# Statistics for all nodes at once, norms on ScalarE, and products beside the first gathers, ahead of layers 2 and 3 of a graph network

## What was changed

Both stages lose the two-part buffer. Three arrays for all nodes (`h_all`, `hn_all`, `msg_all`) and the statistics lie in `acc`, which is free there. VectorE takes mean and variance with one `bn_stats` and one `bn_aggr` per block (25 of each), then adds epsilon, takes the reciprocal of ScalarE's root and makes a shift once for all 25 blocks. ScalarE applies scale, shift and ReLU in one activation per block (Identity in place of ReLU for the second norm of n3). POOL's gates on `stage_free` ahead of L2A and L3 are gone. In n3 the loop is unrolled, all table parts are made before any product is added, and SP no longer waits for one part before it issues the next. The root term `s2` and the degree factors move to the start of L2F.

```
@@ SP @@
-                sp.dma_start(table_rows(t_h2, i), hs2[i % 2]).then_inc(ph("n2_table"), 16)
+                sp.dma_start(table_rows(t_h2, i), h_all[:, i * CB:(i + 1) * CB, :]).then_inc(ph("n2_table"), 16)
...
-            node_table("n3", t_h3, vs)
+            for i in range(CH):
+                sp.wait_ge(ph("node_filled"), FILLED["n3"] + i + 1)
+                sp.dma_start(table_rows(t_h3, i), msg_all[:, i * CB:(i + 1) * CB, :]).then_inc(ph("n3_table"), 16)
@@ POOL @@
             gate(ph("n2_table"), 16 * CH)
-            gate(ph("stage_free"), FREE["n2"])
             gathers("L2A", 1, t_h2, F, ring)
...
             gate(ph("n3_table"), 16 * CH)
-            gate(ph("stage_free"), FREE["n3"])
             gathers("L3", 1, t_h3, F, ring)
@@ DVE @@
+            def statistics(stage, wait=None):
+                for b in range(NB):
+                    if wait is not None:
+                        dve.wait_ge(ph("node_normed"), wait + b + 1)
+                    flow.did(V.bn_stats(bst[:, b, :], (x if wait is None else h_all)[:, b, :]))
+                dve.wait_ge(ph("flow"), flow.start + flow.n)
+                for b in range(NB):
+                    flow.did(V.bn_aggr(mean_var[:, b, :], bst[:, b, :]))
+                dve.wait_ge(ph("flow"), flow.start + flow.n)
+                link(V.tensor_scalar(dev, mean_var[:, :, 1], 1e-5, None, ALU.add))
+                dve.sem_inc(ph("node_var"), 1)
+                dve.wait_ge(ph("node_root"), ROOTS["n2"] + VARS[stage] + 1)
+                link(V.reciprocal(inv, dev))
+                link(V.scalar_tensor_tensor(shift, mean_var[:, :, 0], -1.0, inv, ALU.mult, ALU.mult))
+                dve.sem_inc(ph("node_scale"), 1)
...
-            norm_n2(0)
+            statistics("n2")
             for i in range(CH):
-                if i + 1 < CH:
-                    norm_n2(i + 1)
                 keep_n2(i)
...
             softmax(2, 1, 2, False)
+            link(V.tensor_scalar(sums[:, :, 3], deg[0][:, :], 1.0, None, ALU.max))
+            V.tensor_scalar(deg[1][:, :], deg[1][:, :], 1.0, None, ALU.max).then_inc(ph("deg_ready"), 1)
             dve.wait_ge(ph("sm_back"), 6)
...
+            link(V.tensor_tensor(x[:, :, :], x[:, :, :], s2, ALU.add))
+            dve.wait_ge(ph("deg_root"), 1)
+            link(V.reciprocal(sums[:, :, 2], sums[:, :, 1]))
+            link(V.reciprocal(sums[:, :, 3], sums[:, :, 0]))
             each_half(dve, mix)
...
+            statistics("n3")
+            statistics("n3b", NORMED["n3"])
+            for i in range(CH):
+                part = slice(i * CB, (i + 1) * CB)
+                dve.wait_ge(ph("node_normed"), NORMED["n3b"] + (i + 1) * CB)
+                link(V.tensor_tensor(hn_all[:, part, :], hn_all[:, part, :], rows3[:, 0:1, :].to_broadcast([P, CB, F]), ALU.mult))
+                link(V.tensor_tensor(hn_all[:, part, :], hn_all[:, part, :], rows3[:, 1:2, :].to_broadcast([P, CB, F]), ALU.add))
+                dve.sem_inc(ph("n3_hn"), 1)
+                link(V.tensor_tensor(msg_all[:, part, :], hn_all[:, part, :], bc(sums[:, part, 2], F), ALU.mult))
                 dve.sem_inc(ph("node_filled"), 1)
@@ ACT @@
+            def norm(stage, i, to, what, x_):
+                for b in range(i * CB, (i + 1) * CB):
+                    A.activation(to[:, b, :], x_[:, b, :], what, bias=shift[:, b:b + 1], scale=inv[:, b:b + 1]).then_inc(ph("node_normed"), 1)
+            def keep_h2(i):
+                act.wait_ge(ph("node_normed"), NORMED["n2"] + (i + 1) * CB)
+                act.sem_inc(ph("node_filled"), 1)
                 act.wait_ge(ph("node_turned"), TURNED["n2"] + i + 2)
                 A.activation(h2T[:, i * CN:(i + 1) * CN], psf[:, 0:CN], ACT.Copy).then_inc(ph("node_hT"), 1)
+            root("n2")
+            norm("n2", 0, h_all, ACT.Relu, x)
+            for i in range(CH):
+                if i + 1 < CH:
+                    norm("n2", i + 1, h_all, ACT.Relu, x)
+                keep_h2(i)
@@ PE, n2 @@
+            turn_h("n2", 0, h_all)
             for i in range(CH):
                 pe.wait_ge(ph("node_hT"), HT["n2"] + i + 1)
+                if i + 1 < CH:
+                    turn_h("n2", i + 1, h_all)
                 if i:
                     pe.wait_ge(ph("n2_evac"), i * (CB + 1))
```

More of the change, by code:

```diff
@@ L222, in gnn_stack @@
         vs = carve(2560, [CB, F])
-        hs2 = [hs, vs]
+        h_all, hn_all, msg_all = (accf[:, n * NP:(n + 1) * NP].rearrange("p (b f) -> p b f", f=F) for n in range(3))
+        bst = view(accf, 3 * NP, [NB, 6])
+        mean_var = view(accf, 3 * NP + 160, [NB, 2])
+        dev, inv, shift = (accf[:, 3 * NP + 224 + 32 * n:3 * NP + 224 + 32 * n + NB] for n in range(3))
         st = sb("st", [P, 64])
@@ L310, in gnn_stack @@
         N1 = NLN + 3
-        N2 = NLN
         N2B = 3 * CB
-        N3 = 2 * NLN + 4
         DONE, at_ = {}, 0
-        for stage, per in (("n0", NLN), ("n1", N1), ("n2", N2), ("n2b", N2B), ("n3", N3), ("n4", 2)):
+        for stage, per in (("n0", NLN), ("n1", N1), ("n2b", N2B), ("n4", 2)):
             DONE[stage] = at_
@@ L1341, in _ @@
-                s.end()
+                link(V.tensor_tensor(x[:, part, :], x[:, part, :],
+                                     psf[:, 1024:1024 + CN].rearrange("p (b f) -> p b f", f=F), ALU.add))
+                dve.sem_inc(ph("n3_added"), 1)
             link(V.memset(zero_b, 0.0))
@@ L1460, in _, with root @@
             each_half(act, exp_l1c)
-            for i in range(CH):
-                act.wait_ge(ph("node_dve"), DONE["n2"] + i * N2 + VAR)
-                A.activation(st[:, 32:32 + CB], st[:, 24:24 + CB], ACT.Sqrt).then_inc(ph("node_root"), 1)
+            def root(stage):
+                act.wait_ge(ph("node_var"), VARS[stage] + 1)
+                A.activation(dev, dev, ACT.Sqrt).then_inc(ph("node_root"), 1)
+                act.wait_ge(ph("node_scale"), VARS[stage] + 1)
+            def norm(stage, i, to, what, x_):
[4 more added lines that the diff above has]
+                act.sem_inc(ph("node_filled"), 1)
                 act.wait_ge(ph("node_turned"), TURNED["n2"] + i + 2)
                 A.activation(h2T[:, i * CN:(i + 1) * CN], psf[:, 0:CN], ACT.Copy).then_inc(ph("node_hT"), 1)
+            root("n2")
+            norm("n2", 0, h_all, ACT.Relu, x)
+            for i in range(CH):
+                if i + 1 < CH:
+                    norm("n2", i + 1, h_all, ACT.Relu, x)
+                keep_h2(i)
             def sum_heads(i, h):
@@ L1525, in _ @@
             each_half(act, scale_l2f)
-            act.wait_ge(ph("deg_ready"), 1)
-            A.activation(sums[:, :, 1], sums[:, :, 3], ACT.Sqrt)
-            A.activation(sums[:, :, 0], deg[1][:, :], ACT.Sqrt).then_inc(ph("deg_root"), 1)
-            with act.Fori(0, CH) as i:
-                for n in (0, 1):
-                    act.wait_ge(ph("node_dve"), DONE["n3"] + i * (2 * NLN + 4) + n * NLN + VAR)
-                    A.activation(st[:, 32:32 + CB], st[:, 24:24 + CB], ACT.Sqrt).then_inc(ph("node_root"), 1)
+            root("n3")
+            for i in range(CH):
+                norm("n3", i, h_all, ACT.Relu, x)
+            root("n3b")
+            for i in range(CH):
+                norm("n3b", i, hn_all, ACT.Identity, h_all)
+            for i in range(CH):
                 act.wait_ge(ph("node_turned"), TURNED["n3"] + i + 2)
-                act.wait_ge(ph("node_mm"), MM["n3"] + i)
-                A.activation(hT, psf[:, 0:CN], ACT.Copy).then_inc(ph("node_hT"), 1)
+                A.activation(h2T[:, i * CN:(i + 1) * CN], psf[:, 0:CN], ACT.Copy).then_inc(ph("node_hT"), 1)
             with act.Fori(0, CH) as i:
@@ L1939, in _ @@
             open_sums(7, False).then_inc(ph("closed"), 1)
-            with pe.Fori(0, CH) as i:
-                pe.wait_ge(ph("node_dve"), DONE["n3"] + i * (2 * NLN + 4) + 2 * NLN + 1)
-                transposes().then_inc(ph("node_turned"), 1)
-                pe.wait_ge(ph("node_hT"), HT["n3"] + i + 1)
-                by_block(w3T[:, 0, :]).then_inc(ph("node_mm"), 1)
+            for i in range(CH):
+                pe.wait_ge(ph("n3_hn"), i + 1)
+                turn_h("n3b", i, hn_all)
+                pe.wait_ge(ph("node_hT"), HT["n3b"] + i + 1)
+                if i:
+                    pe.wait_ge(ph("n3_added"), i)
+                by_block(w3T[:, 0, :], h2T[:, i * CN:(i + 1) * CN]).then_inc(ph("node_mm"), 1)
             pe.wait_ge(ph("sums_zero"), 4)
```

63 lines of the change are left out of this document (18 added, 45 removed).

## The program it belongs to

```
h = relu(layernorm(x));  x = x + L0(h)        # two weighted segment sums
h = relu(layernorm(x));  x = x + L1(h)        # attention, 4 heads
h = relu(layernorm(x));  x = x + L2(h)        # q.k per edge, softmax, weighted sums; twice
h = relu(layernorm(x));  x = x + L3(h)
# L3: hn = layernorm(h) * gamma + beta
#     message = segment_sum((hn / sqrt(deg_out))[src], dst) / sqrt(deg_in)
#     return [hn, message] @ W.T + b
```

## The kernel as it stood

| what | us |
|---|---|
| median of 3 runs | 6306.6 |
| the profiled execution, its own time | 6324.2 |
| its span | 6322.4 |
| POOL busy | 4311.9 |
| VectorE busy | 3196.4 |
| TensorE busy | 3112.5 |
| ScalarE busy | 1013.7 |

### One profiled run, no edit

The page is one execution under the profiler, slowest core; times in us unless marked ns, Lnnn a source line. Parts: engine busy times, 40 slices in busy tenths (PEclk is TensorE's granted clock), DMA queues, the critical chain, the costliest instruction groups (busy, mean ns, idle before and its releaser), DMA issues.

```text
span 6322.4 us, 75370 instructions
## 1 busy us (share of the span) xinstructions
PE 3112.5 (49%) x16552; PEld 2140.9 (34%) x16561; DVE 3196.4 (51%) x6381; ACT 1013.7 (16%) x3725; POOL 4311.9 (68%) x4783
## 2 busy tenths in 40 slices
PE   3434345433335702444777557779766633323333
PEld 2333344423325602443333222224333333322333
DVE  8888322232235842333788888881366653352111
ACT  1121000000000000000355446660000022210000
POOL 1787777767777776776577747750477677736774
PEclk9999999955555555665999879999766655555666
DMA  2212111221123503333222311120344433321222
GB/s 55 62 24 66 41 48 48 47 27 26 26 16 75 110 1 69 79 80 65 65 77 76 74 31 47 47 38 25 93 127 128 110 94 97 98 54 43 51 51 42
DMA packets 238933, 384.52 MB, mean 61 GB/s; under 512 B 98245, under 2 KB 124338, under 8 KB 238770
## 3 DMA queue, kind: packets, MB, share of 16 engines
q0 software_dynamic: 146208, 263.16, 18.9%
q1 hardware_dynamic: 92666, 120.69, 7.2%
HBM read 363.52 MB, written 20.04 MB: 61 GB/s over the span
## 4 chain that ended last, share of the span: by engine, by line
POOL 48%; issue 28%; DVE 11%; PE 7%; DMA 2%; DVEq 1%; POOLq 1%; ACT 0%; SPq 0%; ACTq 0%; PEldq 0%
POOL work L614 36%; POOL rec_by_dst L575 6%; POOL rec_by_src L575 4%; DVE acc L1214 3%; PE ps L1866 2%; PE ps L1899 1%; POOL idx_slot L609 1%; PE ps L1901 1%; PE ps L1694 1%; DVE work L1218 1%; DVE work L715 1%; DVEq L368 1%; DVE work L761 1%; PE ps L1686 0%; DMA work<-t_v,idx_slot 0%
## 5 line engine op out<-in xcount | busy, mean ns | idle before, releaser
L614 POOL DMA_INDIRECT work<-t_v,idx_slot x1248 | 1270.7, 1018 | 366.3 <-issue 332.0
L614 POOL DMA_INDIRECT work<-t_h,idx_slot x1248 | 1217.6, 976 | 442.3 <-issue 324.6
L1629 PE MATMUL ps<-work 128*128 128x128 f32 (+1 forms) x2496 | 659.5, 447 | 718.7 <-DMA work<-t_v,idx_slot 369.2
L1629 PEld LDWEIGHTS ps<-work 128*128 128x128 f32 x2496 | 588.3, 331 | 766.6 <-issue 742.7
L817 DVE TENSOR_TENSOR work<-rec_d,iota_f 128x1024 f32<-128x1024 f32 (+1 forms) x208 | 255.1, 1227 | 649.6 <-PE ps L1629 457.9
L817 DVE TENSOR_TENSOR work<-rec_s,iota_f 128x1024 bf16<-128x1024 f32 x104 | 127.4, 1225 | 804.0 <-PE ps L1629 803.4
L1866 PE MATMUL ps<-work 128*128 128x512 f32 x832 | 436.1, 674 | 155.6 <-DVE work L1218 137.6
L575 POOL DMA_INDIRECT rec_by_src<-sc_rec_s,sc_idx x400 | 427.7, 1069 | 115.5 <-issue 106.3
L614 POOL DMA_INDIRECT work<-t_xl,idx_slot x416 | 413.9, 995 | 120.1 <-issue 111.0
L614 POOL DMA_INDIRECT work<-t_k,idx_slot x416 | 402.8, 968 | 120.1 <-issue 111.0
L575 POOL DMA_INDIRECT rec_by_dst<-sc_rec_d,sc_idx x400 | 403.5, 1009 | 115.5 <-issue 106.7
(11 more groups left out here) (379 smaller groups left out, 5995.1 us busy)
## 6 DMA issues: line engine op xcount, KB each, us to landing
work<-relT_by_dst SPq DMA_DIRECT2D x156, 256.0 KB
work<-t_v,idx_slot POOLq DMA_INDIRECT x1248
work<-t_h,idx_slot POOLq DMA_INDIRECT x1248
work<-relT_by_src SPq DMA_DIRECT2D x52, 256.0 KB
work<-dloT_by_src SPq DMA_DIRECT2D x52, 256.0 KB
work<-loT_src SPq DMA_DIRECT2D x50, 256.0 KB
work<-loT_dst SPq DMA_DIRECT2D x50, 256.0 KB
work<-t_xl,idx_slot POOLq DMA_INDIRECT x416
```

The costliest lines, as they stand in the source:

```text
L614: nc.gpsimd.indirect_dma_start(landing[:, h * HU + k, 0:width], None, table, bass.IndirectOffsetOnAxis(ap=idx_slot[:, h * HU + k:h * HU + ...
L1629: ins = M.matmul(psum_blocks[:, ds(b, 1), 0:width], oh[:, s, :], ring[:, h * HU + k, 0:width].unsqueeze(1), start=False, stop=False)
```

## On the chip

The kernel now needs 1.2% less time.

The changed kernel takes 6233.5 us (median of 4 runs, 6229.99 to 6237.24), the kernel before beside it 6309.3 us (6306.47 to 6312.12): a ratio of 0.988, 95% interval 0.9863 to 0.9897. That is 75.8 us less. In a second comparison it was 0.9877 (0.9861 to 0.9894), 76.7 us less. The profiled execution has a span of 6230.8 us.

A forecast was written before the change was run, and what follows sets the result against it. POOL's gathers were taken as the bound, with node stages costing what they keep POOL waiting. Gains of 21.6 us (n2) and 54.9 us (n3 with L2F) sum to 76.5 us, from 6306.6 to 6230 us; range 6219 to 6256.

The forecast's parts named there:

- the three terms: Predicted changes by stage: n2 gains 21.6 us, n3 58.8 us less, the start of L2F loses 3.9 us.
- What bounds the kernel: Whole kernel: POOL's gathers set the pace, so an earlier first gather in L2A and L3 comes out in full.
- The doubt whether VectorE could follow the earlier gathers in L2A: Rival, chance 0.07: VectorE sets L2A's pace, 6248 us; the forecast had it 10 us late, made up in 8 halves.
- Statistics: Means and variances in n2 and n3: 25 bn_stats at 0.20, 25 bn_aggr at 0.12, small operations 1.2: 9.2 us a set.
- the bounds: Cheapest and dearest prices in n2 and n3: bn_stats 0.19 to 0.36 us, bn_aggr 0.08 to 0.20 us.
- The row chosen for the price: Price of bn_aggr in n2 and n3: nearest row a small copy of 16 elements, 0.17 us; 0.12 us taken.
- the sentence that stood outside the sum: Statistics in n2 and n3: 58 cycles plus one per element, 0.19 and 0.07 us, would make the sum some 4 us lower.
- Norms on ScalarE: Activations of 128 columns with two per-partition operands in n2 and n3: 0.39 us from start to start, 0.30 to 0.48.
- n2: Node stage ahead of L2A, from the addition to x to POOL's index copy: 37.5 us against 59.1, gain 21.6 us.
- n3: Node stage ahead of L3, from the addition to POOL's index copy: 44.8 us against 103.6, 58.8 us less.
- The start of L2F: Root term's addition and two reciprocals ahead of the first one-hots: 3.9 us lost, POOL's wait 10.3 us against 6.40.

The follow-up runs named there:

- table_first: Changed kernel, but in n2 ScalarE makes the last norms before later copies and SP issues last writes without waiting: 6226.5 us, ratio 0.9872 to the kernel before.

## Review

### Why the prediction was right

It said 6230 us (6219 to 6256); 6233.5 and a gain of 75.8 us came, with 76.5 us summed. That the two lie within 1 us is in part luck: the stages gained 79.3 us, with errors of 2.4, 1.3 and -0.9 us in the three terms, and some 3 us that no stage shows brought the medians back. Point by point:

- **What bounds the kernel.** Right: POOL's pace in L2A and L3 is what it was, and putting either gate back costs most of what its stage loses (15 to 16 of 19.7 us and 12 to 14 of 16.3 within the profiles). The doubt whether VectorE could follow the earlier gathers in L2A was settled for POOL: VectorE is late but the ring doesn't run full. It was late for longer than I said, up to 3175.91 us, some 14 halves and not 8, because its first multiplication came when 13.9 us had been lost against the data and not 10. table_first shows how near the edge is: 9.6 us earlier, and POOL waits 4.10 us.
- **Statistics.** Predicted 9.2 us for a set, measured 5603.52 - 5595.36 = 8.2 us: bn_stats 0.197 us each (0.20 taken), bn_aggr 0.070 us (0.12 taken; it lies below even the 0.08 of the bounds). That makes the second bn_aggr in n3 1.2 us cheaper too. The row chosen for the price, a copy of 16 elements, gives a duration, 0.17 us; a bn_aggr lasts 0.15 us, but the next begins after 0.07. An estimate by the formula of the Trainium skill (VectorE: DVE Perf Modes, The TRN2 errata) gave 0.07 and 0.19 us; the trace agrees with both as times from start to start, not as durations (0.15 and 0.28 us), and the sentence that stood outside the sum was nearer than the sum.
- **Norms on ScalarE.** 0.389 us from start to start in 25 of them (9.72 us), 0.39 taken: right.
- **n2.** 35.1 us for 37.5: 1.0 us from the statistics, 0.5 from the second turn, a write of 2.1 us where 2.8 stood, and the fourth part's turn and copy half a microsecond, not 1.6, behind the products of the second; against this the second part's products took 6.6 us and not 5.5, since the third part's turn and its handovers lie between and had been left out. The granted clock behaved as read: products begin at the low level (2.05 and 1.96 us for a block), and from the third block on 1.10 us.
- **n3.** 43.5 us for 44.8: 2.3 us from two sets of statistics and what follows them, given back in part by 15 operations that took 13.9 us, not 12.9, since the third of each part and the first of the next wait another 0.15 us each.
- **The start of L2F.** 4.8 us for 3.9. A wait of 0.46 us gave way to 4.2 us of work and a handover of 0.37 us to the one-hots, and another 0.6 us came behind these: POOL is released 6.22 us after their start in place of 5.64. TensorE's first 16 products there ran at a granted clock of 0.52 in the changed kernel (the low level), after it had stood idle for 3.98 us while VectorE ended the root term's addition and made the reciprocals, the one-hots and the first mixed tiles, and of 0.95 in the kernel before (nearly all at the high one), close behind 2.44 us of other products. VectorE and ScalarE wait for them there. The prediction had no term for that. Before, and then after:

```profile
5088.25 1.29 PE L1933 MATMUL ps<-work 128*128 128x128 f32 x8
5089.78 1.36 PE L1933 MATMUL ps<-work 128*128 128x128 f32 x8 [0.24 <-DVE work L1307]
```

```profile
5058.31 3.83 PE L1959 MATMUL ps<-work 128*128 128x128 f32 x16 [3.98 <-DVE work L1310]
```

- **The gates.** Not priced singly by the prediction, and they are 36 of the 84 us by which the two copies come earlier. The missing waits are 17.8 us of them, if the two add; the rest, some 30 us, was not taken apart.

The sum of the stages, 79.3 us, is 3 us more than the difference of the medians. The stages' intervals repeat to hundredths (n3) or within a microsecond or so (n2), the sweeps between them to some microseconds, and that remainder stays unassigned.

### What to carry to other kernels

A node stage is worth what it keeps the busiest engine waiting; find the gate that this engine waits on, and ask of each item behind it whether it needs that item or only its place in the program. Short operations without waits between them cost far less than the same with waits (0.07 against 0.22 us here), and one pass over all blocks makes room for that: 17.8 us hung on it here. And which engine is cheaper for an operation matters less than which engine is on the path: the interval grew by 5.0 us with each norm 0.12 us cheaper.
